# Row numbers of a block in a table of their own, and the router's scores ahead of the last products

**Profiler page.** How to read it: one execution, slowest core, us unless ns; L and a number is a source line. 1 busy time by engine, 2 the same in 40 slices (tenths; PEclk the granted TensorE clock), 3 DMA queues, 4 the chain that set the end, 5 groups by cost and what they waited for, 6 DMA issues and landing times.

```text
span 443.8 us, 5698 instructions
## 1 busy us (share of the span) xinstructions
PE 317.1 (71%) x1625; PEld 211.1 (48%) x1625; DVE 203.4 (46%) x709; ACT 138.1 (31%) x428; POOL 149.9 (34%) x243
## 2 busy tenths in 40 slices
PE   1899999799895878328489957776676662489610
PEld 1366665577563534125255536554454451256500
DVE  5255553345236666414755423333333231657396
ACT  1256775521108635102000003333343331153200
POOL 1369988501100113920177732234333333000000
PEclk9999999999985886858979999889999998589955
DMA  6969500000940000010022341223332322710005
GB/s 162 273 174 317 175 1 1 2 0 9 323 133 1 0 1 0 1 33 1 12 103 100 107 130 51 90 71 104 96 95 86 111 63 67 253 73 0 1 2 187
DMA packets 36185, 37.84 MB, mean 85 GB/s; under 512 B 5422, under 2 KB 31791, under 8 KB 36146
## 3 DMA queue, kind: packets, MB, share of 16 engines
q1 hardware_dynamic: 31762, 28.90, 22.1%
q0 software_dynamic: 3408, 8.41, 5.4%
q10 hardware_dynamic: 976, 0.08, 0.2%
HBM read 21.74 MB, written 16.55 MB: 86 GB/s over the span
## 4 chain that ended last, share of the span: by engine, by line
PE 17%; DMA 15%; POOL 8%; issue 8%; DVE 6%; ACT 2%; POOLq 0%; DVEq 0%; SPq 0%
DMA YS<-YB,XB 7%; DMA XB<-XS 6%; POOL XS L2354 4%; PE psU L2466 3%; POOL XS L2362 3%; PE psU L2532 3%; PE psY L2517 2%; PE psG L2456 2%; DVE WGU L2747 1%; PE psY L2484 1%; DVE GT L2726 1%; DVE WGU L2751 1%; DMA YR<-YS 1%; ACT YB L2582 1%; PE psG L2511 1%
## 5 line engine op out<-in xcount | busy, mean ns | idle before, releaser
L2370 POOL DMA_INDIRECT YS<-YB,XB x39 | 38.3, 983 | 74.0 <-ACT YB L2582 66.8
L2466 PE MATMUL psU<-WGU,XT 128*128 x156 | 43.8, 406 | 0.1
L2697 DVE TENSOR_SCALAR LK<-psU 128x128 f32<-128x128 f32 x39 | 11.3, 291 | 69.8 <-PE psU L2466 69.8
L2569 ACT COPY XT<-psG 128x256 f32<-128x256 f32 x39 | 14.6, 374 | 89.2 <-PE psG L2456 89.0
L2456 PE MATMUL psG<-ident,XB 128*128 128x128 f32 x78 | 17.3, 308 | 33.6 <-DMA XB<-XS 33.6
L2456 PEld LDWEIGHTS psG<-ident,XB 128*128 128x128 f32 x78 | 9.5, 150 | 45.2 <-DMA XB<-XS 39.2
L1194 POOL TENSOR_SCALAR UU<-UU,rs 128x257 f32<-128x257 f32 x32 | 29.8, 931 | 0.0
L2466 PEld LDWEIGHTS psU<-WGU,XT 128*128 128x128 f32 x156 | 28.3, 201 | 3.0 <-issue 0.5
L1359 ACT ACTIVATE UU<-UU,nm 128x129 f32<-128x129 f32 x64 | 28.4, 452 | 0.7 <-DVE nm L1468 0.7
L1468 DVE CUSTOM_DVE_ANT_0 UU<-psS,BI 128x129 f32<-128x129 f32 x64 | 19.1, 355 | 17.8 <-PE psS L1247 17.8
L2354 POOL DMA_INDIRECT XS<-AI,SI x16 | 15.6, 974 | 30.2 <-DVE SI L2660 25.7
(11 more groups left out here) (311 smaller groups left out, 703.3 us busy)
## 6 DMA issues: line engine op xcount, KB each, us to landing
XS<-PZ SPq DMA_DIRECT2D x1, 5011.5 KB, 18.6
XB<-XS SPq DMA_DIRECT2D x39, 128.5 KB, 2.1
YR<-YS SPq DMA_DIRECT2D x4, 1024.0 KB, 5.3
BI<-in_bias SPq DMA_DIRECT2D x4, 512.0 KB, 9.1
out_dram<-WGU SPq DMA_DIRECT2D x4, 512.0 KB, 3.0
X<-in_x SPq DMA_DIRECT2D x2, 768.0 KB, 10.2
BI<-in_bias SPq DMA_DIRECT2D x4, 256.0 KB, 8.2
Wo<-in_wo SPq DMA_DIRECT2D x1, 1024.0 KB, 7.2
```

The lines of the kernel that those rows point to most:

```text
L2370: pool.indirect_dma_start(YS[:, :], bass.IndirectOffsetOnAxis(ap=XB[i][:, n, D:D + 1].bitcast(I32), axis=0), YB[i][:, n, :], None, bounds_ ...
L2466: mm = pe.matmul(psU[b % 2][:, n * D:(n + 1) * D], XT[b % 2][:, k, n * P:(n + 1) * P], WGU[:, k, bass.ds(which[b], 1), :].rearrange("p a m ...
```

**Timings so far.**

| what | value |
|---|---|
| runs | 445.54, 454.16, 448.89 us; median 448.89 |
| the profiled execution's own time, its span | 445.54 us, 443.8 us |
| busy share of the span | PE 71%, PEld 48%, DVE 46%, ACT 31%, POOL 34% |
| largest groups of POOL | L2370, store of a block: x39, 38.3 us busy, 74.0 us idle before, 66.8 of it ended by ACT YB L2582 |
| idle time of PE before `turned`, L2456 | 33.6 us, ended by DMA XB<-XS |

**Computes.**

```python
def moe(x):
    scores = softmax((x @ wt.T + cond @ wg.T) / 2)          # (2048, 8)
    topk_w, topk_idx = top_k(scores, 2)                      # normalised to sum 1
    y_all[e] = (leaky(x @ w_gate[e]) * (x @ w_up[e])) @ w_down[e]
    y = topk_w[0] * y_all[topk_idx[0]] + topk_w[1] * y_all[topk_idx[1]]
    return y + (leaky(x @ sw_gate) * (x @ sw_up)) @ sw_down

def ffn(x):                                                  # x: (2, 1024, 256)
    scores = einsum('bld,d->bl', x, w_router)
    top_idx = top_k(scores, 768)                             # of each batch's 1024 rows
    out = x; out[top_idx] = gelu(x[top_idx] @ w_block)
    return out

x = x + ffn(moe(x))
```

**Patch.** VectorE copies the row numbers of each loaded block to a column of a new table IB, one block ahead of the gate that it works on, and the scatter reads them there. A load into the ring waits for that copy in place of the store six blocks before. At the end, the scores of all four chunks come first on TensorE and ScalarE, and the products of the four chunks after them. The diff:

```diff
--- before.py
+++ after.py
@@ -2196,6 +2196,7 @@
                 EBI = tensor(st, "EBI", [1, NBK], I32)
                 XB = [tensor(st, f"XB{i}", [P, SUB, D + 1]) for i in range(RING)]
                 YB = [tensor(st, f"YB{i}", [P, SUB, D]) for i in range(RING)]
+                IB = tensor(st, "IB", [P, NBK, SUB], I32)
                 XT = [tensor(st, f"XT{i}", [P, KD, SLOTS]) for i in range(2)]
                 HT = [tensor(st, f"HT{i}", [P, SLOTS]) for i in range(2)]
                 YR = [tensor(st, f"YR{i}", [P, TT, 2, D]) for i in range(2)]
@@ -2239,6 +2240,7 @@
                 y_done = sem(st, "y_done")
                 s_xb = [sem(st, f"s_xb{i}") for i in range(RING)]
                 bt_done = sem(st, "bt_done")
+                s_ib = sem(st, "s_ib")
                 xt_done = sem(st, "xt_done")
                 bg_done = sem(st, "bg_done")
                 bl_done = sem(st, "bl_done")
@@ -2308,7 +2310,7 @@
                     for b in range(NBK):
                         if b >= RING:
                             sp.wait_ge(bt_done, b - RING + 1)
-                            sp.wait_ge(s_ys[b % RING], used(b % RING, b - RING))
+                            sp.wait_ge(s_ib, b - RING + 1)
                         sp.dma_start(XB[b % RING][:, :, :], xv[b]).then_inc(s_xb[b % RING], 16)
                     for i in range(RING):
                         sp.wait_ge(s_ys[i], 16 * SUB * len(range(i, NBK, RING)))
@@ -2364,11 +2366,11 @@
 
                     for b in range(NBK):
                         i = b % RING
-                        pool.wait_ge(s_xb[i], 16 * (b // RING + 1))
+                        pool.wait_ge(s_ib, b + 1)
                         pool.wait_ge(yb_done, b + 1)
                         for n in range(SUB):
                             pool.indirect_dma_start(
-                                YS[:, :], bass.IndirectOffsetOnAxis(ap=XB[i][:, n, D:D + 1].bitcast(I32), axis=0),
+                                YS[:, :], bass.IndirectOffsetOnAxis(ap=IB[:, b, n:n + 1], axis=0),
                                 YB[i][:, n, :], None, bounds_check=2 * NTOK - 1, oob_is_err=False).then_inc(s_ys[i], 16)
 
                 @blk.tensor
@@ -2539,7 +2541,8 @@
                             scores(c)
                         if c >= 1:
                             own_scores(c - 1)
-                            through_block(c - 1)
+                    for c in range(NC_):
+                        through_block(c)
                     for t in range(NT):
                         q = t % TB
                         if q == 0:
@@ -2581,18 +2584,16 @@
                                 act.wait_ge(s_ys[b % RING], used(b % RING, b - RING))
                             act.copy(YB[b % RING][:, :, :], result(b)[:, 0:SUB * D].rearrange("p (n d) -> p n d", d=D)).then_inc(yb_done, 1)
 
-                    for c in range(NC_ + 1):
-                        if c < NC_:
-                            for k in range(KD):
-                                act.wait_ge(s_yt, KD * c + k + 1)
-                                act.copy(FT[:, k, c * CH:(c + 1) * CH], psG[k][:, :]).then_inc(s_ft, 1)
-                            act.wait_ge(s_sc, c + 1)
-                            act.copy(SR[:, :, :].rearrange("p b n -> p (b n)")[:, c * CH:(c + 1) * CH], scored(c)
-                                     ).then_inc(s_sr, 1)
-                        if c >= 1:
-                            for t in range(TT * (c - 1), TT * c):
-                                act.wait_ge(s_h, t + 1)
-                                act.activation(GE[:, t, :], psU[t % 2][:, 0:D], ACT.Gelu_apprx_tanh).then_inc(s_ge, 1)
+                    for c in range(NC_):
+                        for k in range(KD):
+                            act.wait_ge(s_yt, KD * c + k + 1)
+                            act.copy(FT[:, k, c * CH:(c + 1) * CH], psG[k][:, :]).then_inc(s_ft, 1)
+                        act.wait_ge(s_sc, c + 1)
+                        act.copy(SR[:, :, :].rearrange("p b n -> p (b n)")[:, c * CH:(c + 1) * CH], scored(c)
+                                 ).then_inc(s_sr, 1)
+                    for t in range(NT):
+                        act.wait_ge(s_h, t + 1)
+                        act.activation(GE[:, t, :], psU[t % 2][:, 0:D], ACT.Gelu_apprx_tanh).then_inc(s_ge, 1)
 
                 @blk.vector
                 def _(dve):
@@ -2690,7 +2691,14 @@
                             dve.wait_ge(down_done, m + 1)
                             dve.tensor_copy(Y[:, TT * c:TT * (c + 1), :], psY[c % 2][:, :, :]).then_inc(y_done, 1)
                     dve.wait_ge(y_done, NC_)
-                    for b in range(NBK):
+                    for b in range(NBK + 1):
+                        if b < NBK:
+                            dve.wait_ge(s_xb[b % RING], 16 * (b // RING + 1))
+                            dve.tensor_copy(IB[:, b, :], XB[b % RING][:, :, D:D + 1].bitcast(I32).rearrange("p n o -> p (n o)")
+                                            ).then_inc(s_ib, 1)
+                        b = b - 1
+                        if b < 0:
+                            continue
                         gate_up_b = psU[b % 2][:, 0:SUB * D].rearrange("p (n w m) -> p n w m", w=2, m=M)
                         lk = LK[b % 2][:, 0:SLOTS].rearrange("p (n m) -> p n m", m=M)
                         dve.wait_ge(bg_done, b + 1)
```

**After the run.** Faster: a run takes 9.4% less time than it did.

The kernel takes 409.97 us (median of 12 runs, 404.73 to 413.59) against 449.62 us before (445.54 to 454.16, 12 runs): a ratio of 0.906, with a 95% interval of 0.901 to 0.911. By the medians the gain is 39.7 us. The profiles are of the fastest run before and of the slowest run after, and their spans lie only 31.9 us apart (443.8 and 411.9 us). In the one after the first load of the expert blocks starts 5.8 us later (267.92 against 262.11 us). The code ahead of it is untouched by the change, and TensorE's granted clock there was 0.67 instead of 0.76 between 150 and 200 us; that this clock made the delay was not tested. So what follows compares stretches.

The account below looks back on a forecast made before the run. The prediction took the store-to-load wait as the old bound and the engines' own pace as the new one: 38 x (2.68 - 1.75) is 35 us, taken as 33, so 448.9 - 33 = 416 us, range 410 to 424.

Parts of the forecast that it names:

- The main cause: Expert blocks: each load waits for the scatter store six blocks earlier; a table of row numbers removes this, saving 33 us.
- the pace of a block once the wait is gone: Expert blocks: with the store wait gone, the engines' own pace leaves 1.75 us a block.
- some jitter and a lower clock: Expert blocks: allowance on top of TensorE's 1.65 and GpSimd's 1.63 us a block, giving 1.75 us.
- The old pace: Expert blocks before the change: 101.8 us from first store's packets to last landing, 38 further blocks, 2.68 us each.
- transfers that overlap and for the fill: Expert blocks: loads and stores now overlap and the fill stays, so 33 us is taken instead of 35.
- TensorE and GpSimd as near equal limits: Expert blocks, between stalls: TensorE starts wide products 1.65 us apart, GpSimd its stores 1.63 us apart, close together.
- Loads and stores that collide: Expert blocks, rival: GpSimd's store takes 3.0 us instead of 1.63, stage 114 us, kernel 461 us; chance of slower 0.02.
- The reordering at the end: Kernel's end: TensorE is busy 9.2 of 10 us with the same products, so about 0 +- 1 us.

**Why the prediction was right in its cause and wrong in its size.**

- **The main cause, as forecast.** Before, the load of a block waited until the store of the block six earlier had landed, since that store read its row numbers from the tile to be loaded. A turn of store, load, matmuls and eviction carried three blocks; the one that the prediction read took 7.72 us, and by the mean of all blocks it is 3 x 2.625 = 7.9 us. With the row numbers in a table the load waits for a transpose and a 0.14 us copy, and the kernel went from 449.62 to 409.97 us. With that one wait put back, and the table kept, it took 447.06 us beside 446.5 us of the kernel before (ratio 0.994, 0.988 to 0.9998): the wait is the gain, to within a few us.
- **The step that failed: the pace of a block once the wait is gone.** The prediction took 1.75 us a block, "some jitter and a lower clock" on top of the 1.63 to 1.65 us seen between stalls. Measured were 1.63 us with no jitter in the middle of the blocks, and 1.605 us on the mean from first to last store, as the last few stores follow faster. 38 x (1.75 - 1.605) = 5.5 us were left out of the gain. The lower clock didn't come: in the blocks the granted clock had been 0.91 to 0.99, and with TensorE busy in all of 280 to 333 us it was 1.00. So the sum gave 33 us saved and 416 us, where 39.7 us and 409.97 us were measured. That is 0.03 us under the range that began at 410; with runs from 404.73 to 413.59 us, on which side of 410 the median fell is chance, and the miss of 6 us is not.
- **The old pace was taken a little too high.** 2.68 us a block included the landing of the last store, which stays whatever the pace; from store to store it was 2.625 us, so that 38 x 0.055 = 2.1 us were put into the gain that aren't there. Measured from store to store the blocks gave back 99.7 - 61.0 = 38.7 us, against 35 us in the prediction's sum. Of these it took 33, for transfers that overlap and for the fill: the blocks lost nothing to the first, and the fill grew by 1.3 us in the one trace after. The 1.0 us between 38.7 and 39.7 us is not assigned to anything.
- **TensorE and GpSimd as near equal limits: half right.** The prediction read the 1.63 us between two stores as GpSimd's own pace. It was TensorE's: 0.87 + 0.11 + 0.43 + 0.22 = 1.63 us of matmuls and transposes a block (gate and up, turn of the hidden rows, down, turn of the next block), end to end in the chain of waits. The Trainium skill ("FP8 and Floating Point Precision", Matmul Precision) tells of four passes through the array for true FP32: by it the 256 columns of the product with the down weights would take an estimated 256 x 4 / 2.4 = 427 ns at 2.4 GHz, and the trace agrees with 0.43 us. With half of the products with the gate and up weights left out (0.43 us a block) stores came every 1.29 us, so GpSimd had 0.34 us of slack. The last stores of the kernel before already showed it: they start 1.28 to 1.41 us apart, with gaps of 0.30 to 0.42 us.

```profile
367.64 0.98 POOL L2370 DMA_INDIRECT YS<-YB,XB  x1 [1.89 <-ACT YB L2582]
369.05 0.98 POOL L2370 DMA_INDIRECT YS<-YB,XB  x1 [0.42 <-issue]
370.43 0.98 POOL L2370 DMA_INDIRECT YS<-YB,XB  x1 [0.40 <-ACT YB L2582]
371.71 0.98 POOL L2370 DMA_INDIRECT YS<-YB,XB  x1 [0.30 <-issue]
```

- **Loads and stores that collide: didn't come.** The prediction's rival had a store take 3.0 us on GpSimd when loads and stores are in flight together. The mean busy share of the DMA engines was between 0.22 and 0.31 in the blocks before and between 0.46 and 0.50 after, yet a store on GpSimd stayed at 983 ns, and loads landed in 2.1 us as before.
- **The reordering at the end: nothing, as forecast.** With the table alone and the old order the kernel took 408.14 us beside 446.5 us, a ratio of 0.908 where both parts give 0.906. With the new order alone it took 449.34 us beside 446.5 us. These times leave room for a few us; the traces don't. From the first transposes of the scores to the counts the four traces have 34.2 us (before), 33.6 (both parts), 33.2 (table alone) and 34.0 (order alone): TensorE does the same products there and the counts stand behind them all.

**What to carry to other kernels.**

Here a store that took its row numbers from a corner of an input tile kept the whole tile from being loaded again until it had landed; copy the few numbers elsewhere, and the ring is as deep as it looks. When a wait is to go, sum the durations of the next engine's steps for one turn from the rows between stalls (here 1.63 us) and take that as the new pace, without a margin for jitter that no row shows. A gap that the profile puts down to "issue", before an instruction of an engine that is fed by another, need not be that engine's own cost: look at its closest pair of instructions anywhere in the trace before calling it a limit.

**What the runs showed of the hardware.**

- Short stalls need not cost TensorE its clock. In the kernel after it was granted 1.00 from 280 to 333 us, busy throughout; with the old wait put back it was 1.00 as well between 300 and 340 us, though TensorE was busy for only 27.27 of 40 us there. In that run's stretch ahead of it, 280 to 300 us, busy for 15.04 of 20 us, it was 0.89. With no matmul at all, between 347.5 and 351.5 us of the kernel after, it was 0.50. The Trainium skill ("TensorE: Matmul & The Clock Gate", Part 1: The HAM clock gate) says that the default is the throttled state of 1.2 GHz and that activity lifts it to 2.4 GHz; the 0.50 of the idle stretch and the 1.00 of the busy one agree.
- An indirect store of 128 rows of 1 KB costs GpSimd 1.29 us from one to the next when results wait for it, as they did with half of the products with the gate and up weights left out: 0.98 to 1.00 us and a gap of 0.30 us.
